# Lists of steps for each engine, fp32 projections and zero-filled query stacks in a decoder layer

### What is the reference?

```python
x = layernorm(x + self_attention(x))                  # 100 tokens, 256 wide, 16 heads of 16
x = layernorm(x + cross_attention(x, ctx_1024, mask)) # 361 keys, biases bq, bk, bv, bo
x = layernorm(x + ffn(x))                             # 256 -> 1024 -> 256

# attention, a head at a time:
scores = q @ k.T / sqrt(16)           # cross: where(mask, scores, -1e8)
out = softmax(scores) @ v             # then out @ Wo.T (+ bo)

# ffn: both weights made ternary, rows divided by their root mean square before each product
w_t = sign(w) * (abs(w) > 0.5 * mean(abs(w)))
rms = sqrt(sum(x * x)) / sqrt(d)
x_norm = x / (rms + 1e-8)
h = gelu(x_norm @ w_up_t.T);  y = ternary_linear(h, w_down)
```

### What was edited?

- Each engine has a list of its own (ORDER_SP, ORDER_POOL, ORDER_ACT, ORDER_DVE, ORDER_PE) and walks it; the turns of the PSUM banks follow ORDER_PE. Some steps are split in two (the parts of the maxima and their row, the division and the low part of the feed-forward input), so that they can stand apart.
- The output projections, the cross query projection and the bias projection are fp32 products, with wo_s, wq_c and wo_c kept in fp32; their splits and the low parts of what they multiply are gone.
- Query parts hold a head pair once; the stacks of the queries are zeroed by GpSimd ahead of time, and each head's 16 rows go into their own columns, in DMAs of half the heads each. In self attention ScalarE's queue issues the second head's.
- ScalarE's queue also issues 5 loads (wq_s, wv_s, ctx0, bk, bq); the order of the loads is another.
- The ones products, 13 before ahead of all else, are now 9 there and 3 at each of 7 places in ORDER_PE: three before self_max, two inside the feed-forward part, two behind the last product.
- The addition of the epsilons moves from GpSimd to VectorE, and the cross keys' high part is made from their fp32 copy, not from PSUM.

```diff
-WHOLE_WEIGHTS = ["wq_s", "wk_s", "wv_s"]
+WHOLE_WEIGHTS = ["wq_s", "wk_s", "wv_s", "wo_s", "wq_c", "wo_c"]
+KEPT_WEIGHTS = ["wo_s", "wq_c", "wo_c"]
...
-WARM_STEP = 4
+WARM_STEP = 3
+LATE_WARM = 3
...
-ORDER_TABLE = """
-load 0.0, load 1.0, load 2.0, load 3.0, load 4.0, load 5.0, load 6.0, 
-stack_ones 0.0, load 7.0, load 8.0, qk_self 0.0, load 9.0, ctx_split 0.0, w_split 3.0, stack_ones 1.0,
-load 10.0, qk_self 1.0, stack_ones 2.0, load 11.0, qk_stack 0.0, k_ctx 0.0, any_keys 0.0, query_table 0.0, qk_stack 1.0,
...
+ORDER_SP = units("""
+load 0.0, load 4.0, load 2.0, load 8.0, load 6.0, qk_stack 0.0, qk_stack 1.0, load 10.0, load 14.0, load 9.0, load 17.0,
+self_max_row 0.0, load 13.0, load 16.0, load 12.0, load 20.0, load 15.0, self_max_row 1.0, load 21.0, load 18.0,
+k_ctx_stack 0.0, q_cross_stack 0.0, k_ctx_stack 1.0, q_cross_stack 1.0, cross_max_row 0.0, load 19.0, k_ctx_stack 2.0,
...
+ORDER_POOL = units("""
+stack_ones 0.0, stack_ones 1.0, stack_ones 2.0, ctx_split 0.0, stack_ones 3.0, stack_ones 4.0, stack_ones 5.0, k_ctx 0.0,
...
+q_cross 2.0, k_ctx 3.0, self_out 3.0, x2_base 3.0, q_cross 3.0, cross_out 0.0, cross_out 1.0, ffn_rms 0.0, ffn_rms 1.0,
+cross_out 2.0, ffn_rms 2.0, up 0.0, square_sum 0.0, up 0.1, up 0.2, up 0.3, square_sum 0.1, square_sum 0.2, square_sum 0.3,
+cross_out 3.0, hidden_rms 0.0, ffn_rms 3.0, up 1.0, up 1.1, up 1.2, square_sum 1.0, square_sum 1.1, square_sum 1.2, up 1.3,
+hidden_rms 1.0, up 2.0, up 2.1, up 2.2, up 2.3, square_sum 1.3, square_sum 2.0, square_sum 2.1, square_sum 2.2,
...
+ORDER_ACT = units("""
+act_load 1.0, act_load 3.0, act_load 5.0, act_load 7.0, qk_self 0.0, act_load 11.0, ctx_split 0.0, qk_stack_high 0.0,
+w_split 3.0, qk_stack_low 0.0, qk_self 1.0, qk_stack_low 1.0, k_ctx 0.0, qk_stack_high 1.0, v_self 0.0, v_self 1.0,
+self_scores 0.0, self_scores 0.1, self_scores 0.2, self_scores 0.3, w_split 4.0, attn_copy 0.0, self_scores 1.0,
+self_scores 1.1, self_scores 1.2, self_scores 1.3, self_norm_turn 0.0, ctx_split 1.0, w_sum 0.0, self_scores 2.0,
...
+ORDER_PE = units("""
+warm 0.0, warm 1.0, qk_self 0.0, qk_self 1.0, k_ctx 0.0, warm 2.0, self_max 0.0, self_max 0.1, self_max 1.0, self_max 1.1,
+any_keys 0.0, v_self 0.0, self_max_row 0.0, self_max 2.0, v_self 1.0, self_max 2.1, self_scores 0.0, self_max 3.0,
...
+up 1.3, warm 3.0, down 0.0, warm 4.0, ffn_in 3.0, hidden_rms 1.0, up 2.0, up 2.1, up 2.2, up 2.3, down 1.0, hidden_rms 2.0,
+hidden_rms 3.0, down 2.0, down 3.0, warm 5.0, warm 6.0
+""")
...
+        w_kept = sb("w_kept", [128, len(KEPT_WEIGHTS) * w_words], F32)
+        w_in = {n: t[:, i * w_words:(i + 1) * w_words].rearrange("p (k n) -> p k n", k=HALVES)
+                for t, names in ((raw, [n for n in WEIGHT_NAMES if n not in KEPT_WEIGHTS]), (w_kept, KEPT_WEIGHTS))
+                for i, n in enumerate(names)}
...
-        q_parts = bufs("q_parts", 2, [128, 2, JOINT, HALVES, 2, TOK], F16)
+        q_parts = bufs("q_parts", 2, [128, 2, JOINT, HALVES, TOK], F16)
...
-        qx32 = sb("qx32", [128, HALVES, 2, TOK], F32)
-        qx_parts = bufs("qx_parts", 2, [128, 2, HALVES * 2 * TOK], F16)
+        qx32 = sb("qx32", [128, HALVES, TOK], F32)
+        qx_parts = bufs("qx_parts", 2, [128, 2, HALVES * TOK], F16)
...
+        def stack_head(queue, stack_of, words, part, places, e, stacked):
+
+            for n in places:
+                row = n * PAIR_ROWS + e * HD
+                queue.dma_start(stack_of[row:row + HD, e * words:(e + 1) * words], part[e * 64:(e + 1) * 64]).then_inc(stacked, 16)
...
             def qk_stack(p, _):
                 s, n = work_use(("qk_self", p, 0))
-                q_stack, k_stack = arena[:, p * q_words:(p + 1) * q_words], arena[:, k_at + p * k_words:k_at + (p + 1) * k_words]
-                q_part, k_part = ([parts[p][:, t].rearrange(free) for t in range(2)]
-                                  for parts, free in ((q_parts, "p b h e n -> p (b h e n)"), (k_parts, "p b h n -> p (b h n)")))
+                q_stack, k_stack, q_part, k_part = self_stacks(p)
+                sp.wait_ge(stack_zero_set, p + 1)
+                sp.wait_ge(qk_hi, 2 * p + 1)
+                stack_head(sp, q_stack, q_words // 2, q_part[0], Q_PLACES[0], 0, qk_stacked[p])
                 sp.wait_ge(stack_ones_set, 1)
-                sp.wait_ge(qk_hi, 3 * p + 2)
-                stack_rows(q_stack, q_part[0], Q_PLACES[0], qk_stacked[p])
-                sp.wait_ge(qk_hi, 3 * p + 3)
+                sp.wait_ge(qk_hi, 2 * p + 2)
                 stack_rows(k_stack, k_part[0], K_PLACES[0], qk_stacked[p])
                 sp.wait_ge(work_copied[s], n + 1)
-                stack_rows(q_stack, q_part[1], Q_PLACES[1], qk_stacked[p])
+                stack_head(sp, q_stack, q_words // 2, q_part[1], Q_PLACES[1], 0, qk_stacked[p])
                 stack_rows(k_stack, k_part[1], K_PLACES[1], qk_stacked[p])
...
                 for h in range(HALVES):
-                    for dst in (kx32, kx_parts[b % 2][:, 0]):
-                        last = act.activation(dst[:, h, :], work[s][:, h, 0:CTX], ACT.Identity, scale=1.0 / W_SCALE,
-                                              bias=bk_sb[:, h:h + 1])
+                    last = act.activation(kx32[:, h, :], work[s][:, h, 0:CTX], ACT.Identity, scale=1.0 / W_SCALE,
+                                          bias=bk_sb[:, h:h + 1])
                 last.then_inc(work_copied[s], 1)
...
+                if n == 0:
+                    for p in range(2):
+                        rows = arena[0:TERM_ROWS, p * q_words:(p + 1) * q_words]
+                        pool.memset(rows.bitcast(F32), 0.0).then_inc(stack_zero_set, 1)
                 rows = [arena[0:SELF_ROWS, k_at:k_at + 2 * k_words], *(s[:, :] for s in kst_rows + qst_rows)][n]
                 pool.memset(rows.bitcast(F32), ROW_SCALE_PAIR).then_inc(stack_ones_set, 1)
+                if n > KBUFS:
+                    pool.wait_ge(stack_ones_set, n + 1)
...
-                pool.wait_ge(mv_done[kind], b + 1)
-                pool.tensor_scalar(veps[kind][:, b, :], mv[kind][:, b, 1:2], EPS, None, ALU.add).then_inc(veps_done[kind], 1)
                 pool.wait_ge(veps_done[kind], b + 1)
                 pool.tensor_tensor(rstd[kind][:, b, :], veps[kind][:, b, :], half_neg[:, 0:1], ALU.pow).then_inc(rstd_done[kind], 1)
...
-                for e in range(2):
-                    act.activation(q_parts[p][:, 0, :, :, e].rearrange("p b h n -> p h b n"), q, ACT.Copy,
-                                   scale=head_sel[:, e:e + 1]).then_inc(qk_hi, 1)
+                act.activation(q_parts[p][:, 0].rearrange("p b h n -> p h b n"), q, ACT.Copy, scale=SCALE).then_inc(qk_hi, 1)
...
-            def high_part(unit, dst, done):
+            def turned(unit, dst, done):
                 act.wait_ge(tail_filled, tail_use(unit) + 1)
                 act.activation(dst, halves(tail), ACT.Copy).then_inc(done, 1)
 
             def norm_turn(unit):
-                high_part(unit, oT_parts[NORM_TURNS.index(unit) % 2][:, 0], oT_hi)
+                turned(unit, oT[NORM_TURNS.index(unit) % 2][:], tail_copied)
 
...
-                for e in range(2):
-                    for h in range(HALVES):
-                        c = 2 + HALVES * e + h
-                        last = act.activation(qx32[:, h, e], tail[:, h * TOK:(h + 1) * TOK], ACT.Identity,
-                                              scale=qtab[:, e, b:b + 1], bias=qtab[:, c, b:b + 1])
+                    act.wait_ge(qx_stacked[b - 2], 16 * 6)
+                for h in range(HALVES):
+                    last = act.activation(qx32[:, h], tail[:, h * TOK:(h + 1) * TOK], ACT.Identity,
+                                          scale=qtab[:, 0, b:b + 1], bias=qtab[:, 1 + h, b:b + 1])
...
-                for e in range(2):
-                    for h in range(HALVES):
-                        dve.scalar_tensor_tensor(out=q_parts[p][:, 1, :, h, e], in0=q[:, h], scalar=head_sel[:, e:e + 1],
-                                                 in1=q_parts[p][:, 0, :, h, e], op0=ALU.mult, op1=ALU.subtract)
-                dve.wait_ge(qk_hi, 3 * p + 3)
+                dve.wait_ge(qk_hi, 2 * p + 1)
+                for h in range(HALVES):
+                    dve.scalar_tensor_tensor(out=q_parts[p][:, 1, :, h], in0=q[:, h], scalar=SCALE,
+                                             in1=q_parts[p][:, 0, :, h], op0=ALU.mult, op1=ALU.subtract)
...
-                dve.tensor_copy(bv_parts[:, 0], spread).then_inc(bv_hi, 1)
-                dve.wait_ge(bv_hi, 1)
-                dve.tensor_tensor(bv_parts[:, 1], spread, bv_parts[:, 0], ALU.subtract).then_inc(bv_lo, 1)
+                dve.tensor_copy(bv_cols[:], spread).then_inc(bv_set, 1)
...
-            def low_part(parts, hi_done, n):
-                dve.wait_ge(hi_done, n)
-                dve.tensor_tensor(parts[:, 1], halves(tail), parts[:, 0], ALU.subtract).then_inc(tail_copied, 1)
...
+                dve.wait_ge(mv_done[kind], b + 1)
```

(114 more changed lines are left out.)

263 lines of the change are left out of this document (140 added, 123 removed).

### What does the profiler show before the change?

How to read it: one execution, slowest core, us unless ns; L and a number is a source line. 1 busy time by engine, 2 the same in 40 slices (tenths; PEclk the granted TensorE clock), 3 DMA queues, 4 the chain that set the end, 5 groups by cost and what they waited for, 6 DMA issues and landing times.

```text
span 153.1 us, 3540 instructions; the slowest of 8 cores (149.0 to 153.1 us)
## 1 busy us (share of the span) xinstructions
PE 125.6 (82%) x1332; PEld 96.1 (63%) x1332; DVE 98.5 (64%) x230; ACT 83.3 (54%) x192; POOL 60.3 (39%) x96
## 2 busy tenths in 40 slices
PE   6995228999888879869998999999699884789960
PEld 6993126675755445647655796676476664779950
DVE  3029709196621599879979998797745379345452
ACT  4045600258579658558767955558368895306000
POOL 5009494000013532481427020030504389997542
PEclk9999955599999999999999999999969999755899
DMA  3999999230969102979217220000000000000002
GB/s 88 207 310 175 151 142 169 63 106 5 201 143 375 54 0 87 139 125 279 74 33 123 31 80 2 4 2 4 2 0 6 2 0 0 4 0 6 25 0 80
DMA packets 9527, 12.63 MB, mean 83 GB/s; under 512 B 1638, under 2 KB 7718, under 8 KB 9254
## 3 DMA queue, kind: packets, MB, share of 16 engines
q1 hardware_dynamic: 9510, 12.41, 37.2%
HBM read 6.63 MB, written 0.41 MB: 46 GB/s over the span
## 4 chain that ended last, share of the span: by engine, by line
PE 52%; DVE 19%; ACT 10%; POOL 6%; DMA 5%; issue 4%; SPq 2%; POOLq 0%; DVEq 0%; ACTq 0%
PE work L899 9%; PE attn L1022 8%; PE score L1014 6%; PE work L1150 6%; DVE nmax_c L729 6%; DMA arena<-k_parts 5%; PE tail L899 5%; PE work L976 4%; PE work L1156 3%; POOL arena L492 3%; ACT qx L620 3%; PE tail L1056 2%; PE work L966 2%; POOL arena L497 2%; SPq L360 2%
## 5 line engine op out<-in xcount | busy, mean ns | idle before, releaser
L576 ACT ACTIVATE prob<-score 120x400 f32<-120x400 f32 (+2 forms) x64 | 30.8, 504 | 12.8 <-PE score L1014 10.0
L729 DVE TENSOR_REDUCE nmax_c<-work 100x2 f32<-100x722 f32 x32 | 27.7, 900 | 1.5 <-PE work L976 1.4
L1014 PE MATMUL score<-qst_c,kst_c 99*120 99x200 f16 (+1 forms) x96 | 16.9, 267 | 0.0
L1022 PE MATMUL attn<-prob,v_c 120*32 120x100 f32 (+1 forms) x384 | 16.1, 264 | 0.3 <-ACT prob L576 0.3
L976 PE MATMUL work<-kst_c,qst_c 97*100 97x361 f16 x64 | 15.4, 327 | 0.5 <-DVE nmax_c L729 0.5
L1014 PEld LDWEIGHTS score<-qst_c,kst_c 99*120 99x120 f16 (+1 forms) x96 | 10.6, 138 | 3.7 <-issue 2.1
L1022 PEld LDWEIGHTS attn<-prob,v_c 120*32 120x32 f32 (+1 forms) x384 | 8.1, 112 | 6.2 <-issue 2.2
L485 POOL TENSOR_TENSOR qx_parts<-qx,qx_parts 128x400 f16<-128x400 f32 x4 | 4.0, 1008 | 16.9 <-ACT qx_parts L624 16.9
L848 DVE TENSOR_TENSOR arena<-late,arena 128x200 f16<-128x200 f32 (+1 forms) x12 | 7.8, 667 | 4.5 <-ACT arena L647 4.3
L723 DVE TENSOR_REDUCE nmax_s<-work 100x8 f32<-100x800 f32 x8 | 7.6, 986 | 4.7 <-PE work L966 4.5
L438 POOL TENSOR_TENSOR ctx_parts<-ctx_sb,ctx_parts 128x722 f16<-128x722 f32 x4 | 6.4, 1588 | 9.8 <-ACT ctx_parts L523 9.8
(11 more groups left out here) (146 smaller groups left out, 279.4 us busy)
## 6 DMA issues: line engine op xcount, KB each, us to landing
kst_c<-kx_parts SPq DMA_DIRECT2D x12, 180.5 KB
ctx_sb<-in_ctxT SPq DMA_DIRECT2D x4, 361.0 KB, 6.3
arena<-q_parts SPq DMA_DIRECT2D x6, 200.0 KB, 6.5
qst_c<-qx_parts SPq DMA_DIRECT2D x12, 100.0 KB, 2.7
raw<-in_w_up SPq DMA_DIRECT2D x1, 1024.0 KB, 8.2
raw<-in_w_down SPq DMA_DIRECT2D x1, 1024.0 KB, 7.2
arena<-k_parts SPq DMA_DIRECT2D x6, 100.0 KB, 7.6
xT_sb<-in_xT SPq DMA_DIRECT2D x2, 200.0 KB, 4.5
```

The source lines that it names most:

```text
L576: act.activation(prob[n % PRING][0:keys, :], score[n % 2][0:keys, 0:4 * TOK], ACT.Exp).then_inc(exp_done, 1)
L729: dve.tensor_reduce(nmax["c"][b % 2][:, 2 * k:2 * k + 2], work[s][0:TOK, :, 0:CTX], AX.X, ALU.max, negate=True)\
L1014: last = pe.matmul(score[n % 2][0:keys, h * 2 * TOK:(h + 1) * 2 * TOK], kst_c[b % KBUFS][0:CROSS_ROWS, pair, k0:k0 + keys], qst_c[b % QBUF ...
L1022: last = pe.matmul(attn[32 * slot:32 * slot + 32, g, 0:TOK], v_of(head_of(g, slot)), prob[n % PRING][0:keys, slot * TOK:(slot + 1) * TOK], ...
```

### What were the times without the change?

| | |
|---|---|
| median of 3 runs | 154.67 us (153.59 to 155.15) |
| the profiled execution | 154.9 us |
| its span on the slowest core (core 6) | 153.1 us |
| spans of the 8 cores | 149.0 to 153.1 us |
| busy: PE, PEld, DVE, ACT, POOL | 125.6, 96.1, 98.5, 83.3, 60.3 us |
| mean granted TensorE clock, core 6 | 0.921 of full speed |

### Faster or slower?

Change in run time: -4.6%.

| | before | changed |
|---|---|---|
| median | 154.69 us | 146.88 us |
| lowest and highest of 4 runs | 153.59 and 155.15 us | 145.81 and 147.85 us |
| the profiled execution | 154.9 us | 147.48 us |
| its span on the slowest core | 153.1 us (core 6) | 145.6 us (core 4) |
| spans of the 8 cores | 149.0 to 153.1 us | 137.1 to 145.6 us |

The ratio is 0.954, with a 95% interval from 0.949 to 0.959: 4.6% faster. The changed kernel alone, measured again on a second chip, had a median of 144.37 us beside 153.92 us for the kernel before, so medians from different chips can differ by 2.5 us for one kernel. Some executions of either kernel run slower, with a lower clock on some cores; a ratio compares the undisturbed ones alone, a median takes in all.

The account below looks back on a forecast made before the run. It took PE's wait for self stacks, nearly full PE and DVE from 50 to 110 us, and POOL in the end stage as bounds; 5, 2 and 1.5 us sum to 8.5, cut to 7.9: 146.8 us, range 141.5 to 152.5.

Parts of the forecast that it names:

- The first step: Start, PE's wait for the self stacks: stacks 3.5 us earlier and 1.5 us more from the clock, 5 us.
- The second step: 50 to 110 us, PE and DVE nearly full: DVE loses some 9 us, projections turn fp32; only 2 us gain.
- The 0.84 us set against it: Output projection before the change, 0.84 us in the chain, compared with an estimated 0.87 us for the fp32 products replacing it.
- at most 2: PE time from 50 to 110 us: all projections turned fp32 add at most 2 us.
- The third step: End stage, POOL busy 13.9 of 15 us: deviation ahead of squares, small POOL additions to DVE, 1.5 us.
- The way to the other side: Stacks packet-bound, ScalarE's queue issues hold up activations, fp32 lengthens PE by 2 us: 156.5 us; slower by over 1%: 0.08.
- 0.6 taken off for misplaced waits: Whole kernel: engines' own lists may misplace a wait, so 7.9 us is taken off, not the sum of 8.5 us.

### Why the total was right and two of its three steps were not

The total was right, 146.8 us forecast and 146.88 us measured, but by luck: it was the sum of three steps of which only the last had about the right size, and the misses of the other two cancelled.

The main cause of the gain is the order of TensorE's own list in cross attention, which the forecast did not count at all. Value products use 32 columns of the array each. Eight of them, one step, took 0.31 us alone, but six steps in a row took 1.17 us, 0.14 us once and 0.17 us for each; and the step behind a stretch of them was 0.14 us longer as well. The change puts the same 48 value steps into 17 stretches instead of 36. With the values spread out again and nothing else touched the kernel took 153.97 us and not 146.88 us (7 us apart by these medians, 5 us by the ratios to the kernel before, 0.989 and 0.954), and TensorE was busy 61.2 us in the cross stage and not 55.3 us (2.5 us more were a wait that the spreading made).

- The first step, self stacks 3.5 us earlier and 1.5 us more from the clock, 5 us in all, missed. The reading of the wait was sound: the key stacks' wait of 7.75 us is gone, and a key stack lands 2.8 us after its issue instead of 7.6 us. But the first maxima came only 1.6 us earlier, since the key weight landed 7.5 to 8.7 us after its issue, by core, and not 4.4 to 5.6 us. It now stood behind both token loads in its own queue (400 KB, where one token load and the query weight had been 456 KB), beside 873 KB on ScalarE's queue. With the key weight put ahead of the second token load, and the value weight and the context taken off ScalarE's queue, the first maxima came 1.8 us earlier again. The rest was given back up to the first cross maximum, 0.8 us early on the median core. The clock was not given back but moved: on cores 4 and 7 it fell to about half between 30 and 40 us, and on core 4 TensorE had just waited 2.5 us for the row of maxima, whose DMA took 5.19 us behind 1.1 MB of loads; no run tests whether the wait caused the fall. Core 2, whose clock was 1.00 in those 10 us, had its first cross maximum at 48.8 us, core 4 at 53.7 us, no earlier than the slowest core before.
- The second step, only 2 us in the cross stage since TensorE (PE) is full there too, missed: the stage gained 8.0 us on the median core and 5.2 us on the slowest, core 4, whose clock was at half for 10 us of it. The step took busy time for work. The busy rows counted 0.14 us at both edges of every stretch of values, and it could be ordered away. About 1 us more is the clock, which fell to 0.66 from 110 to 115 us on core 0 before; core 1, at 1.00 there, took 64.6 us for the stage where core 0 took 65.7 us. The removed VectorE work was judged rightly as worth little alone: with the old common order and all the removals the kernel took 159.11 us. In the new order the fp32 projections are worth 2.5 to 3 us (149.84 us with the fp16 parts back), because they take a handover out of the chain. Their own time was right for the output projections (0.87 us). The 0.84 us set against it was not: that fp16 projection started behind an idle stretch, and behind other products it took 0.66 us (at 73.99 and 98.03 us on core 0). So each of the eight became 0.2 us longer, and each of the four query projections 0.3 to 0.4 us (0.55 us before, 0.87 to 0.98 us after). That is about 3 us of TensorE for all twelve by this estimate, and not "at most 2"; in the cross stage it was 1.9 us.
- The third step, 1.5 us in the end stage, was near: 2.3 us from the last exponential to the end on the median core. Without the ones products there it took 32.3 us and not 31.4 us, so they are worth about 1 us of it, where the forecast had counted such products for the start alone. The rest is the order. The small additions moved from GpSimd, which the forecast counted, show no worth of their own: with them moved and the old common order back the end took 34.5 us, and 33.7 us before the change.
- The way to the other side, stacks bound by packets and ScalarE held up by its queue, did not happen: issues on ScalarE's queue took 0.55 to 0.65 us each, but in a part where ScalarE was busy 4.94 of 10 us.

So 5 + 2 + 1.5 was forecast, with 0.6 taken off for misplaced waits. By the medians over the cores 0.8 + 8.0 + 1.7 came, 10.5 us; on the slowest core, which sets the metric, it was nothing + 5.2 + 2.4, 7.5 us. The 3 us between the two go with core 4's two stretches of half clock, near 30 to 40 us and 54 to 64 us, which most cores had shorter or not at all.

### What carries over to other kernels?

When TensorE is "full", compare what one step costs alone and in a run of its kind before taking its busy time as fixed: narrow-tile products in many short stretches pay at both edges. Grouping them is a matter of all engines' lists, not of TensorE's alone; in the old lists the same grouping made the kernel 4.6% slower. Loads that a second DMA queue issues early compete with the one that the first products wait for: put that one first.

### What did the runs show of the hardware?

- 0.14 us at each edge of a stretch of 32-column products (8 in 0.31 us, 48 in 1.17 us, a score step behind them 0.31 us and not 0.17 us). The number format has no such edge: a score step in fp16 took 0.17 us behind full-width fp32 products, and two fp32 value steps took 0.35 us behind a 32-column fp16 product.
- Two DMA queues share the engines: the same 256 KB weight, issued at 2.1 us in both kernels, took 5.3 us to land behind 456 KB when one queue carried all, and 7.7 us behind 400 KB in its own queue when ScalarE's queue moved 873 KB from about the same time on (core 4). Less stood ahead of it in its own queue, so the other queue is what held it up. The Trainium skill, page "DMA: Bandwidth & Descriptors", section "Queues, rings and completion order", says that each DMA engine goes round between the queues that it has work for; the trace agrees: from 2 to 10 us the two queues moved 0.85 and 0.89 MB on core 4.
- The clock differs from core to core within one execution. In the changed kernel it was 0.52 on core 4 and 1.00 on core 2 from 30 to 40 us, with the same program; core 4 had waited 2.5 us for a DMA just ahead, which need not be the cause.
